# Routing a mixture-of-experts stage by scatter to DRAM instead of running every expert on every row

## The diff under test

Instead of all experts on all rows, each row is sent to its two experts. `rank` and `place` count, with matrix products against a triangular matrix, how many earlier rows chose the same expert, which gives each (row, choice) a slot in the expert's region of the DRAM tensor `routed` (8 regions of 2048 slots of 130 floats: the row, its pair number and its first expert). GpSimd writes the rows there with 32 indirect DMAs of 128 rows. `routed` is filled with blank rows by one DMA of ScalarE's queue at the start of the kernel (8.5 MB in pieces of 520 bytes), placed ahead of ScalarE's first activation. When all counts are known, a table gives for 39 tiles of 128 slots (2 x 2048 / 128 + 7) the expert and the first row. For each tile SyncE loads the rows (65 KB), W1 (256 KB) and W2 (256 KB) of its expert into three rotating buffers; TensorE transposes the rows and makes the two projections with 128 columns, VectorE adds b2, and GpSimd scatters the result to `pairs` in DRAM. At the end four loads of 512 KB bring both results of each row back, VectorE weighs and adds them to `x_all`, and SyncE stores four outputs. The resident `w1`, `w2`, `xn2T` and the gate table go. After each group the place computation is done by VectorE in the next group, between the variance and the reciprocal of the second layernorm.

```diff
...
+SLOTS = TOK
+ROW = D + 2
+NT = 2 * TOK // P + E - 1
...
-        w1 = sb("w1", [P, E, F])
-        w2 = sb("w2", [P, E, FC, P])
...
+        routed = nc.dram_tensor("routed", (E * SLOTS, ROW), F32, kind="Internal").ap()
+        pairs = nc.dram_tensor("pairs", (2 * TOK + 2, D), F32, kind="Internal").ap()
...
+            xt = [sb(f"xt{s}", [P, ROW], stack=st3) for s in range(3)]
+            w1_s = [sb(f"w1_s{s}", [P, F], stack=st3) for s in range(3)]
+            w2_s = [sb(f"w2_s{s}", [P, F], stack=st3) for s in range(3)]
...
+            for j in range(NT):
+                e = sp.value_load(expert_t[0:1, j:j + 1], min_val=0, max_val=E - 1)
+                r = sp.value_load(row_t[0:1, j:j + 1], min_val=0, max_val=(E - 1) * SLOTS + (SLOTS - P))
+                s = j % 3
+                if j >= 3:
+                    sp.wait_ge(s_xTp, j - 2)
+                    sp.wait_ge(s_ys, j - 2)
+                sp.dma_start(xt[s][:], routed[bass.ds(r, P), :]).then_inc(s_xt[s], 16)
+                if j >= 3:
+                    sp.wait_ge(s_hp, j - 2)
+                sp.dma_start(w1_s[s][:], W1[:, bass.ds(e, 1), :].rearrange("p a f -> p (a f)")).then_inc(s_w1[s], 16)
+                if j >= 3:
+                    sp.wait_ge(s_yp, j - 2)
+                sp.dma_start(w2_s[s][:], W2[:, bass.ds(e, 1), :, :].rearrange("p a c d -> p (a c d)")).then_inc(s_w2[s], 16)
+            for s in range(3):
+                sp.wait_ge(s_sent[s], 16 * ((NT - s + 2) // 3))
+            for gi in range(GROUPS):
+                if gi >= 2:
+                    sp.wait_ge(s_accd, gi - 1)
+                sp.dma_start(yp[gi % 2][:], pairs[2 * LANES * P * gi:2 * LANES * P * (gi + 1), :].rearrange(
+                    "(j p k) d -> p j k d", p=P, k=2)).then_inc(s_ypin[gi % 2], 16)
+                if gi >= 1:
+                    sp.wait_ge(s_accd, gi)
+                    sp.dma_start(out[(gi - 1) * LANES * P:gi * LANES * P, :].rearrange("(j p) d -> p j d", p=P),
+                                 acc[(gi - 1) % 2][:]).then_inc(s_outs[(gi - 1) % 2], 16)
+            sp.wait_ge(s_accd, GROUPS)
+            sp.dma_start(out[(GROUPS - 1) * LANES * P:, :].rearrange("(j p) d -> p j d", p=P),
+                         acc[(GROUPS - 1) % 2][:]).then_inc(s_outs[(GROUPS - 1) % 2], 16)
...
+            def scatter(k):
+                pool.wait_ge(g["slots_ready"], k + 1)
+                for u in range(LANES):
+                    for rank in range(2):
+                        pool.indirect_dma_start(
+                            routed, bass.IndirectOffsetOnAxis(ap=slot_i[:, k, rank * LANES + u:rank * LANES + u + 1], axis=0),
+                            xs[:, LANES * k + u, :], None).then_inc(s_routed, 16)
+            for gi in range(GROUPS):
...
+                if gi == 1:
+                    pool.wait_ge(s_fill, 16)
+                if gi >= 2:
+                    scatter(gi - 2)
...
+            scatter(GROUPS - 2)
+            scatter(GROUPS - 1)
+            for j in range(NT):
+                pool.wait_ge(s_ys, j + 1)
+                pool.indirect_dma_start(pairs, bass.IndirectOffsetOnAxis(ap=dest[j % 3][:], axis=0), ys[j % 3][:], None)\
+                    .then_inc(s_sent[j % 3], 16)
...
+            def rank(k):
+                pe.wait_ge(g["hits_ready"], k + 1)
+                h = hits[:].rearrange("p j e -> p (j e)")
+                pe.matmul(bank[1][:, 0:LANES * E], tris[:], h, start=True, stop=False)
+                pe.matmul(bank[1][:, 0:LANES * E], ones[:], seen[:].unsqueeze(1).to_broadcast([P, LANES, E]), start=False, stop=False)
+                for back in range(1, LANES):
+                    mm = pe.matmul(bank[1][:, back * E:LANES * E], ones[:], h[:, 0:(LANES - back) * E],
+                                   start=False, stop=(back == LANES - 1))
+                mm.then_inc(g["rank_psum"], 1)
...
-                def up_proj(e):
-                    for c in range(FC):
-                        k = FC * E * gi + FC * (e - 1) + c
-                        if e > 0:
-                            pe.wait_ge(s_hV if c % 2 else s_hA, 16 * gi + 2 * (e - 1) + c // 2 + 1)
-                        elif not first:
-                            pe.wait_ge(s_hV if c % 2 else s_hA, 16 * gi)
-                        pe.matmul(HB[c][:], w1[:, e, c * P:c * P + P], xn2T[:, bass.ds(gi * 512, 512)],
-                                  start=True, stop=True).then_inc(s_h1, 1)
-
-                def down_proj(e):
-                    pe.wait_ge(s_hA, 16 * gi + 2 * e + 2)
-                    pe.wait_ge(s_hV, 16 * gi + 2 * e + 2)
-                    if e >= 2:
-                        pe.wait_ge(s_acc, E * gi + e - 1)
-                    elif not first:
-                        pe.wait_ge(s_acc, E * gi)
-                    for j in range(LANES):
-                        for c in range(FC):
-                            mm = pe.matmul(YB[e % 2][:, j * P:j * P + P], hT[e % 2][c][:, j * P:j * P + P], w2[:, e, c, :],
-                                           start=(c == 0), stop=(c == FC - 1))
-                    mm.then_inc(s_y, 1)
...
+            def turn_x(j):
+                pe.wait_ge(s_xt[j % 3], 16 * (j // 3) + 16)
+                if j >= 2:
+                    pe.wait_ge(s_xTs, j - 1)
+                pe.transpose(XB[j % 2][:, 0:P], xt[j % 3][:, 0:D], ident[:]).then_inc(s_xTp, 1)
+
+            def up_proj(j):
+                pe.wait_ge(s_w1[j % 3], 16 * (j // 3) + 16)
+                pe.wait_ge(s_xTs, j + 1)
+                if j >= 2:
+                    pe.wait_ge(s_hA, j - 1)
+                    pe.wait_ge(s_hV, j - 1)
+                for c in range(FC):
+                    mm = pe.matmul((HA, HV)[c // 2][j % 2][:, (c % 2) * P:(c % 2) * P + P], w1_s[j % 3][:, c * P:c * P + P],
+                                   xT[j % 2][:], start=True, stop=True)
+                mm.then_inc(s_hp, 1)
+
+            def down_proj(j):
+                pe.wait_ge(s_w2[j % 3], 16 * (j // 3) + 16)
+                pe.wait_ge(s_hA, j + 1)
+                pe.wait_ge(s_hV, j + 1)
+                if j >= 2:
+                    pe.wait_ge(s_ys, j - 1)
+                for c in range(FC):
+                    mm = pe.matmul(YB[j % 2][:, 0:P], (hA, hV)[c // 2][j % 2][:, c % 2, :], w2_s[j % 3][:, c * P:c * P + P],
+                                   start=(c == 0), stop=(c == FC - 1))
+                mm.then_inc(s_yp, 1)
+            pe.wait_ge(s_tiles, 1)
+            turn_x(0)
+            turn_x(1)
+            up_proj(0)
+            for j in range(NT):
+                if j + 2 < NT:
+                    turn_x(j + 2)
+                if j + 1 < NT:
+                    up_proj(j + 1)
+                down_proj(j)
...
+            act.wait_ge(s_blank, 1)
+            act.wait_ge(s_pool, NPOOL["blank"])
+            act.dma_start(routed.rearrange("(p r) c -> p r c", p=P), blank[:].unsqueeze(1).to_broadcast([P, E * SLOTS // P, ROW])).then_inc(s_fill, 16)
 
             act.wait_ge(s_var0, 1)
             act.activation(ln_sd[:], ln_sd[:], ACT.Sqrt).then_inc(s_sd0, 1)
...
-                for e in range(E):
-                    for c in (0, 2):
-                        act.wait_ge(s_h1, FC * (E * gi + e) + c + 1)
-                        if e >= 2:
-                            act.wait_ge(s_y, E * gi + e - 1)
-                        elif not first:
-                            act.wait_ge(s_y, E * gi)
-                        act.activation(hT[e % 2][c][:], bank[c][:], ACT.Relu, bias=b1_s[:, e, c:c + 1]).then_inc(s_hA, 1)
...
+            def evac_x(j):
+                act.wait_ge(s_xTp, j + 1)
+                if j >= 2:
+                    act.wait_ge(s_hp, j - 1)
+                act.activation(xT[j % 2][:], bank[j % 2][:, 0:P], ACT.Copy).then_inc(s_xTs, 1)
+            evac_x(0)
+            evac_x(1)
+            for j in range(NT):
+                e = act.value_load(expert_t[0:1, j:j + 1], min_val=0, max_val=E - 1)
+                act.wait_ge(s_hp, j + 1)
+                if j >= 2:
+                    act.wait_ge(s_yp, j - 1)
+                for c in range(2):
+                    ins = act.activation(hA[j % 2][:, c, :], bank[2 + j % 2][:, c * P:c * P + P], ACT.Relu,
+                                         bias=b1_s[:, bass.ds(e, 1), c:c + 1].rearrange("p a b -> p (a b)"))
+                ins.then_inc(s_hA, 1)
+                if j + 2 < NT:
+                    evac_x(j + 2)
...
+            def place(k, v):
+
+                dve.wait_ge(g["rank_psum"], k + 1)
+                v.step(dve.tensor_reduce(ghits[:], hits[:].rearrange("p j e -> p e j"), AX.X, ALU.add))
+                v.link(dve.tensor_tensor(place_s[:].rearrange("p j e -> p (j e)"), bank[1][:, 0:LANES * E], ebase[:], ALU.add))
+                v.step(dve.tensor_tensor(seen[:], seen[:], ghits[:], ALU.add))
+                v.link(dve.tensor_tensor(ptmp[:], onehot[:], place_s[:].unsqueeze(1).to_broadcast([P, 2, LANES, E]), ALU.mult))
```

(206 more changed lines are left out.)

67 lines of the change are left out of this document (15 added, 52 removed).

## The computation

```python
x = x + cross_attention(ctx, ctx, layernorm(x), mask)      # 16 heads, 1601 keys
x = x + chunked_memory(layernorm(x))                       # 4 heads of 32, chunks of 64
x = x + ffn(layernorm(x), Wg, W1, b1, W2, b2)

def ffn(x, Wg, W1, b1, W2, b2):            # 8 experts, 128 -> 512 -> 128, top 2
    xs = x.reshape(-1, 128)                # 2048 rows
    weights, sel = top_k(xs @ Wg, 2)
    weights = softmax(weights, axis=1)
    h = relu(einsum('td,edf->etf', xs, W1) + b1[:, None, :])
    out_e = einsum('etf,efd->etd', h, W2) + b2[:, None, :]
    picked = out_e[sel, arange(2048)[:, None]]
    return einsum('tk,tkd->td', weights, picked)
```

## Baseline

| what | value |
|---|---|
| median of 3 runs (lowest, highest) | 1149.7 us (1148.55, 1153.9) |
| span of the profiled execution | 1148.0 us |
| TensorE busy | 934.6 us (81%) |
| VectorE / ScalarE / GpSimd busy | 65% / 44% / 18% |
| chain that ended last, by engine | PE 56%, DVE 28%, issue 8% |
| first up projection of the expert stage starts | 903 us |
| busy in 870 to 1148 us (278 us) | PE 258.9, DVE 105.1, ACT 56.8, POOL 0.0; granted clock 0.96 |
| addition of one expert's result (L1192, 128x128) | 344 ns mean |
| out store of a group, 256 KB, issue to landing | 2.3 us |

### Its profile

The page is one execution under the profiler, slowest core; times in us unless marked ns, Lnnn a source line. Parts: engine busy times, 40 slices in busy tenths (PEclk is TensorE's granted clock), DMA queues, the critical chain, the costliest instruction groups (busy, mean ns, idle before and its releaser), DMA issues.

```text
span 1148.0 us, 20964 instructions
## 1 busy us (share of the span) xinstructions
PE 934.6 (81%) x6354; PEld 661.7 (58%) x6354; DVE 742.9 (65%) x1968; ACT 504.7 (44%) x1636; POOL 210.6 (18%) x235
## 2 busy tenths in 40 slices
PE   1788888888888888888853968858788799999998
PEld 0455555555555555555532857748667476767676
DVE  3677877776777776787766578687795433333333
ACT  1666665665665665665542434343333211111121
POOL 7301110110110110110123815509040000000000
PEclk9899999999999999999985988879889799999999
DMA  5322212212212212211200000000000000000000
GB/s 197 96 73 72 59 48 72 61 47 72 69 38 72 72 36 72 72 47 61 72 22 1 1 2 0 0 0 0 0 0 0 0 1 10 1 10 0 9 0 9
DMA packets 19453, 42.20 MB, mean 37 GB/s; under 512 B 2592, under 2 KB 14272, under 8 KB 19168
## 3 DMA queue, kind: packets, MB, share of 16 engines
q1 hardware_dynamic: 18720, 37.62, 11.1%
q10 hardware_dynamic: 576, 4.22, 1.0%
q0 software_dynamic: 128, 0.02, 0.0%
HBM read 40.80 MB, written 1.05 MB: 36 GB/s over the span
## 4 chain that ended last, share of the span: by engine, by line
PE 56%; DVE 28%; issue 8%; POOL 3%; DVEq 2%; DMA 2%; ACT 0%; SPq 0%; POOLq 0%
PE bank L632 10%; PE bank L454 10%; PE bank L644 10%; PE bank L548 6%; DVE mx L867 6%; PE bank L468 5%; DVE nlold L923 5%; PE bank L461 2%; DVE pT L886 2%; PE bank L541 2%; DMA x_all<-in_x 1%; PE bank L582 1%; DVE nl L916 1%; DVEq L876 1%; PE bank L510 1%
## 5 line engine op out<-in xcount | busy, mean ns | idle before, releaser
L689 ACT ACTIVATE pr<-bank,mx 128x399 f32<-128x399 f32 (+1 forms) x518 | 217.5, 430 | 201.2 <-DVE mx L867 201.1
L454 PE MATMUL bank<-kTm,qbd 128*128 128x404 f32 x518 | 230.6, 540 | 0.0
L461 PEld LDWEIGHTS bank<-ident,pr 128*101 128x101 f32 x1024 | 137.0, 170 | 159.7 <-issue 103.2
L461 PE MATMUL bank<-ident,pr 128*101 128x128 f32 x1024 | 160.2, 280 | 83.2 <-DVE pT L886 67.7
L867 DVE TENSOR_REDUCE mx<-bank 128x1 f32<-128x404 f32 x259 | 146.1, 572 | 104.7 <-PE bank L454 104.5
L363 POOL TENSOR_TENSOR qbd<-qT,head 128x1024 f32<-128x1024 f32 x34 | 64.7, 1903 | 481.6 <-PE bank L454 466.1
L644 PEld LDWEIGHTS bank<-w,hT 128*128 128x128 f32 x1024 | 118.7, 192 | 13.4 <-issue 13.4
L632 PE MATMUL bank<-xn2T,w 128*128 (+1 forms) x256 | 120.5, 618 | 0.0
L644 PE MATMUL bank<-w,hT 128*128 128x128 f32 x1024 | 118.8, 275 | 0.0
L792 ACT ACTIVATE hT<-bank,b_s 128x512 f32<-128x512 f32 x64 | 44.0, 687 | 163.5 <-PE bank L632 163.5
L689 ACT ACTIVATION_READ_ACCUMULATOR pr<-bank,mx 128x1 f32 x518 | 106.1, 205 | 0.0
(11 more groups left out here) (275 smaller groups left out, 1343.3 us busy)
## 6 DMA issues: line engine op xcount, KB each, us to landing
hk<-in_ctxT SPq DMA_DIRECT2D x34, 598.5 KB, 3.7
cw<-in_ctxT SPq DMA_DIRECT2D x34, 202.0 KB, 2.4
mk<-in_mask SPq DMA_DIRECT2D x34, 202.0 KB, 3.3
w<-in_W ACTq DMA_DIRECT2D x2, 2048.0 KB, 11.7
out<-acc SPq DMA_DIRECT2D x4, 256.0 KB, 2.3
mask<-in_mask SPq DMA_DIRECT2D x1, 149.6 KB, 17.0
b2bd<-in_b POOLq DMA_DIRECT2D x4, 4.0 KB, 6.0
wq<-in_WqT SPq DMA_DIRECT2D x1, 64.0 KB, 11.4
```

What stands on the lines that cost most here:

```text
L454: pe.matmul(EB[p][:, 0:W], qbd[s][:, 2 * p:2 * p + 2, :], kTm[s][:], start=True, stop=True).then_inc(s_E, 1)
L461: mm = pe.transpose(TB[p % 2][0:KS, r * P:r * P + P], pr[p % 4][:, r * KS:r * KS + KS], ident[:])
L689: ins = act.activation(pr[p % 4][:, lo:hi], EB[p][:, lo:hi], ACT.Exp, bias=mx[s][:, p:p + 1], accum_out=mx[s][:, k * PAIRS + p:k * PAIRS + ...
```

## Forecast, written ahead of the run

The prediction took a loop of waits through the row buffer, 5.5 us a tile, to bound the expert stage. It summed 903 + 20 (fill) + 6 + 14 (placement, scatters) + 215 (39 tiles) + 22 (end) = 1180 us, range 1125 to 1255.

## Timing with the edit

The kernel now needs 4.0% more time.

The changed kernel takes 1197.15 us (1195.86 to 1198.35, 4 runs), the kernel before 1151.8 us on the same chip: ratio 1.040, 95% interval 1.038 to 1.043, so about 4% slower. TensorE has less to do and the core takes longer.

A forecast was written before the change was run, and what follows sets the result against it.

The forecast's parts named there:

- TensorE's work shrinks: Expert stage: 39 tiles need 78 us of TensorE work instead of about 233, and this was not expected to show.
- The mechanism that was forecast: Expert stage: rows of tile j+2 load only once tile j-1's result leaves PSUM; TensorE stands at their transpose before down projection j.
- The period: Expert stage, one tile's loop: 4.7 us at full clock, 6.7 at clock 0.50; 5.5 taken, 215 us for 39 tiles.
- The end at full clock: Expert stage: lower figure for the loop, 4.7 us a tile, with 2.0 us of it on TensorE.
- The strongest way to the other side: Whole kernel: fill's issue doesn't hold ScalarE, clock stays high, loop 4.7 us: 1126 us; faster by over 0.5% given 0.25.
- the main sum: Whole kernel: 903 + 20 + 6 + 14 + 215 + 22 = 1180 us.
- The step that failed: Kernel start: the blank fill's issue sits ahead of ScalarE's first activation, on which all attention waits; 20 us of delay.
- Placement in the groups: Groups before the expert stage: place computed in three groups adds 6 us.
- The stretch ahead of the first tile: Between groups and expert tiles: place, tile table and the last 16 scatters add 14 us.
- The end was put at 22 us: After the tiles: the last scatter, reading pairs back and the final store add 22 us.
- the sum, 1180: Whole kernel: forecast time 1180 us, range 1125 to 1255; slower given 0.69.
- the term that failed: Kernel start: blank fill delaying ScalarE's first activation, estimated at 20 us.

## Review

### Why the prediction was right

Main cause of the outcome: the expert stage, for which 78 us of TensorE work at the full clock were forecast, is a loop of latencies of 6.37 us a tile (35 periods between the row loads at 941.07 and 1164.16 us), run at a mean granted clock of 0.61. The rows of tile j+2 are loaded only after tile j-1's result has been read, and TensorE stands at their transpose with the down projection of tile j, which is ready, behind it. Six buffers instead of three opened the loop and brought 1197.2 to 1066.4 us. So did moving the transpose behind the down projection, with three buffers, to 1083.0 us. Leaving out the loads of the weights W1 and W2 from the fourth tile on, over three quarters of the stage's DMA traffic (23 instead of 103 GB/s), left the kernel at 1191.8 us.

Point by point:

- That TensorE's work shrinks and that this doesn't show was right. The mechanism that was forecast, VectorE's addition, SyncE, the landing of the rows, transpose and two projections in one chain, is the chain of the trace step by step: 1.9 us landing, 0.33 transpose, 3.5 for the projections, 0.3 for the addition, 0.2 to the next issue.
- The period was put between 4.7 us (full clock) and 6.7 (half clock), and 5.5 was taken; the terms named for it add up to 4.6 and 6.5. It was 6.37, because the granted clock averaged 0.61 in the stage. This term was mis-sized: 215 us for 39 tiles, where the first up projection to the last down projection took 239 us. The end at full clock was measured too: with products that nobody reads put into TensorE's idle time the clock was 1.00, rows followed rows after 4.79 us on average, and the kernel took 1137.1 us.
- The strongest way to the other side, the same loop at a high clock and no delay by the fill, had been put at 1126 us, with 20 us for the end where the main sum has 22. The kernel with the added products took 11 us more than that, with the fill's delay still in it. The clock made the difference between 1% faster and 4% slower. The Trainium skill describes such a case in "TensorE: Matmul & The Clock Gate", section "HAM oscillation — how this bites in real kernels": where the matrix work of a step is shorter than the wait for the next load, each step starts at the low clock, and a loop order that keeps TensorE working avoids it. The trace agrees in outcome: 2.0 us of work at the full clock stood against waits of 2.6 us a tile at a granted clock of 0.61, and the clock was 1.00 once the waits were filled or shortened. It does not agree tile by tile: the tile whose transpose began at 1018.75 us started at a clock of 1.00 and fell to 0.50 during its up projection.
- The step that failed is the start. The fill of 8.5 MB was to hold ScalarE in its issue for 20 us. Its issue took 0.64 us, and ScalarE's first activation ran at 15.09 us, earlier than the 23.99 of before, since the input rows x_all landed after 9.5 us instead of 17.2. (The 4 MB of weights are no longer loaded beside it; that this is the reason was not tried.) The cost sat elsewhere: the first window of the context, issued at 35.97 us amid the fill, landed after 14.51 us, not 2.37. The groups began 7.9 us late, and with the fill moved behind attention they began 7.7 us earlier again (613.5 instead of 621.2 us; that kernel took 1186.4 us). The direction was right, the size 12 us too large, the mechanism wrong.
- Placement in the groups was put at 6 us and took 5.6 in this trace. That agreement is partly luck: in the five variants, none of which changes what the groups compute, they took 287.9 to 292.4 us instead of 287.3, against 281.7 before. The stretch ahead of the first tile was put at 14 us more and took 17.3: sixteen indirect DMAs at 1.26 us on GpSimd end after the tile table, and SyncE starts behind them. The end was put at 22 us and took 1194.7 - 1173.1 = 21.6.

The errors of 12 us too much for the fill and of 24 and 3 too little for the tiles and the stretch ahead of them in part cancelled. That the sum, 1180, misses 1197 by 17 us and not by more is luck.

For the term that failed, ScalarE's issue of the fill and its first activation in the changed kernel (start, duration, engine, line, instruction), then two steps of the chain of waits at the start (start, duration, what):

```profile
2.76 0.64 ACTq L768 DMA_DIRECT2D routed<-blank  x1
...
15.09 0.22 ACT L771 ACTIVATE ln_sd<-ln_sd 128x16 f32<-128x16 f32 x1 [10.38 <-DVE ln_sd L928]
```

```profile
0.89 9.54 DMA x_all<-in_x
...
35.97 14.51 DMA cw<-in_ctxT
```

What stays open: why the mean clock of an unchanged loop differed between kernels (0.61, and 0.65 with the fill moved, which is 6.12 against 5.91 us a tile by the additions of b2), and how the 5.6 us in the groups split between placement and the longer selection. Neither was tried.

### What to carry to other kernels

For a stage fed by rotating buffers, follow one buffer round: who frees it, which load that releases, and what stands behind the instruction that waits for the load in its engine's order. The period of that round, not the busy sum or the bytes, is the cost of a tile, and one instruction placed ahead of ready work can nearly double it (6.12 us against 3.22 here). A loop that leaves TensorE idle in every tile, as here for 2.6 us, should be priced at the low clock as well; if the verdict differs at the two clocks, the forecast has two outcomes and should say so.

### What the runs showed of the hardware

- Added matrix products made a kernel faster: with TensorE busy 127 of 160 us the granted clock was 1.00 and the time 1137.1 us, with 128 of 220 us it was 0.61 and the time 1197.2 us.
- Shorter waits did the same without added work: with the transpose behind the down projection TensorE was busy 74 of 110 us, and with six buffers 77 of 100, at a clock of 1.00 and 0.99.
- A DMA of 8.5 MB in pieces of 520 bytes held its queue's engine for 0.64 us only, but a load of 202 KB issued on another queue meanwhile took six times as long to land (14.51 us instead of 2.37). It took 81.4 us itself amid other loads and 56.4 us where it was moved to the end of attention.
- An indirect DMA of 128 rows took GpSimd 0.96 us, and 1.26 us from one to the next in a series; the median landing was 2.3 us for those into `routed` and 3.7 for those into `pairs`.
